# First layer norm moved into the self-attention block by chunks, moments of the second residual placed between VectorE's other work

### Which function is being tuned?

```python
x = x + attn(layernorm(x))            # 16 heads of 128, segments of 128 tokens, delta-rule memory, causal softmax
x = x + xattn(layernorm(x), ctx, ids) # latent queries and keys, 256 keys, window of 9, softmax
x = x + ffn(layernorm(x))             # Hadamard transform, 8-bit rounding, ternary weights, relu squared
...
def layernorm(x, eps=1e-05):
    m = jnp.mean(x, axis=-1, keepdims=True)
    v = jnp.var(x, axis=-1, keepdims=True)
    return (x - m) / jnp.sqrt(v + eps)
```

### Which lines change?

`layernorm_transposed` is gone. The loads of x (in parts of 2, 2, 4, 4 and 4 tiles), the moments, the normalisation and the turning move into `segment_attention`. Tiles 0 to 3 are turned ahead of the first projection, 4 to 7 between the projections of step 0, and 8 to 15 in step 0, between the projections of step 1. The turned tiles use the PSUM banks of the scores and the attention's output. The low parts of the first weights move from VectorE to GpSimd. The load of Wo into X waits until all 16 tiles are normalised. In `cross_attention` the `bn_stats` of single tiles stand at three places of the last pair's steps, `bn_aggr` follows in two parts (12 tiles and 4), and so do root and refinement (before: four parts each).

```diff
+def span(n, parts):
+    return slice(n * TILES // parts, (n + 1) * TILES // parts) if isinstance(parts, int) else slice(*parts[n])
...
-def layernorm_transposed(nc, X, x_loaded, x_loads, ident, tag, hi, lo):
...
+        X_PARTS = (0, 2), (2, 4), (4, 8), (8, 12), (12, 16)
+        xn = sb("xn", [P, 2, D])
...
+        def turned_bank(t):
+            return (s_ps if t < 8 else ad_ps)[t % 2]
...
         @block.sync
+            load_x(0)
+            sp.dma_start(ident[:, :], d["ident"]).then_inc(ident_loaded, 16)
+            load_x(1)
+            for n in "qk":
+                sp.dma_start(w_raw[n][:, :], d["w" + n][0]).then_inc(raw_loaded[n], 16)
+            load_x(2)
+            sp.dma_start(w_raw["v"][:, :], d["wv"][0]).then_inc(raw_loaded["v"], 16)
             sp.dma_start(mask[:, :], d["causal"]).then_inc(consts_loaded, 16)
             sp.dma_start(betas[:, :], d["betas"]).then_inc(consts_loaded, 16)
-            sp.dma_start(X[:, :, :], d["wo"]).then_inc(wo_loaded, 16)
+            load_x(3)
+            load_x(4)
...
+            sp.wait_ge(xn_ready, TILES)
+            sp.dma_start(X[:, :, :], d["wo"]).then_inc(wo_loaded, 16)
...
         @block.scalar
+            root(act, S, 0, X_PARTS)
+            leading(0)
+            root(act, S, 1, X_PARTS)
+            leading(1)
+            first_weight("q")
+            leading(2)
+            first_weight("k")
+            leading(3)
+            root(act, S, 2, X_PARTS)
+            first_weight("v")
+            project(0, Q, (0,))
+            leading(4)
+            project(0, Q, (1,))
+            leading(5)
+            leading(6)
...
+            project(0, K, (0,))
+            leading(7)
+            project(0, K, (1,))
+            root(act, S, 3, X_PARTS)
+            root(act, S, 4, X_PARTS)
+            project(0, V)
...
-                if nxt:
+                if is_start(g):
+                    for t, (kind, j) in zip((8, 10, 12, 14), ((Q, 0), (Q, 1), (K, 0), (None, None))):
+                        leading(t)
+                        leading(t + 1)
+                        if kind is not None:
+                            project(1, kind, (j,))
+                elif nxt:
...
         @block.vector
+            def normalize(t):
+                dve.tensor_scalar(xn[:, t % 2, :], X[:, t, :], mv[:, t:t + 1, 0], rstd[:, t:t + 1],
+                                  ALU.subtract, ALU.mult).then_inc(xn_ready, 1)
+            def trailing(t):
+                dve.wait_ge(hi_written, t + 1)
+                dve.tensor_tensor(of_tile(xT[1], t), r3(turned_bank(t)[:, :], P), of_tile(xT[0], t).bitcast(F32),
+                                  ALU.subtract).then_inc(lo_written, 1)
+            moments(dve, X, S, x_loaded, 0, X_PARTS)
+            inverse_root(dve, S, 0, X_PARTS)
+            normalize(0)
+            normalize(1)
+            moments(dve, X, S, x_loaded, 1, X_PARTS)
+            inverse_root(dve, S, 1, X_PARTS)
+            trailing(0)
+            normalize(2)
+            trailing(1)
+            normalize(3)
+            moments(dve, X, S, x_loaded, 2, X_PARTS)
+            trailing(2)
+            inverse_root(dve, S, 2, X_PARTS)
+            normalize(4)
+            trailing(3)
+            normalize(5)
+            moments(dve, X, S, x_loaded, 3, X_PARTS)
...
+            def finish(t):
+                trailing(t)
+                if t + 2 < TILES:
+                    normalize(t + 2)
...
+                if start:
+                    finish(8)
+                    finish(9)
                 dve.wait_ge(den_done, g + 1)
...
                 dve.tensor_tensor(linear[:, :], lin_ps[:, :], rec[:, :], ALU.mult).then_inc(lin_ready, 1)
+                if start:
+                    finish(10)
+                    finish(11)
                 if nxt:
                     sigma(g + 1, Q)
+                    if start:
+                        finish(12)
+                        finish(13)
                     sigma(g + 1, K, (0,))
+                if start:
+                    finish(14)
+                    finish(15)
...
         @block.tensor
+            def turn_tile(t):
+                pe.wait_ge(xn_ready, t + 1)
+                if t >= 2:
+                    pe.wait_ge(lo_written, t - 1)
...
-            for kind in (Q, K, V):
-                project(0, kind, 0)
+            for t in range(CT):
+                turn_tile(t)
+            pe.wait_ge(lo_written, CT)
+            project(0, Q, 0, (0,))
+            turn_tile(4)
+            project(0, Q, 0, (1,))
+            turn_tile(5)
+            turn_tile(6)
+            project(0, K, 0, (0,))
+            turn_tile(7)
+            project(0, K, 0, (1,))
+            project(0, V, 0)
...
+                if start:
+                    pe.wait_ge(lo_written, 2 * CT)
+                    for t, (kind, j) in zip((8, 10, 12, 14), ((Q, 0), (Q, 1), (K, 0), (None, None))):
+                        turn_tile(t)
+                        turn_tile(t + 1)
+                        if kind is not None:
+                            project(1, kind, 0, (j,))
...
 # cross_attention, VectorE
+        NORMAL_PARTS = (0, TILES - CT), (TILES - CT, TILES)
...
+                last = is_at(p, PAIRS - 1) and not is_at(c, 0)
+                if last and c >= 2:
+                    statistics_of((CT * c - 6,))
                 reciprocal(g, CT - 1)
...
                 for b in range(2):
+                    if last and c >= 2 and b == 1:
+                        statistics_of((CT * c - 5,))
...
+                if last:
+                    statistics_of((CT * c - 4, CT * c - 3))
...
-                if is_at(p, PAIRS - 1) and not is_at(c, 0):
-                    normal_terms(before)
...
-            for c in range(CHUNKS):
-                if c == CHUNKS - 1:
-                    output(STEPS - 1, c, range(CT))
-                    normal_terms(c)
-                inverse_root(dve, S, c, CHUNKS)
+            statistics_of((10, 11))
+            variances(0)
+            output(STEPS - 1, CHUNKS - 1, range(2))
+            inverse_root(dve, S, 0, NORMAL_PARTS)
+            output(STEPS - 1, CHUNKS - 1, (2, 3))
+            statistics_of(range(TILES - CT, TILES))
+            variances(1)
+            inverse_root(dve, S, 1, NORMAL_PARTS)
```

More of the change, by code:

```diff
@@ L86, in statistics @@
     return S
+def span(n, parts):
+    return slice(n * TILES // parts, (n + 1) * TILES // parts) if isinstance(parts, int) else slice(*parts[n])
 def moments(dve, X, S, x_loaded, n, parts):
-    tiles = range(n * TILES // parts, (n + 1) * TILES // parts)
+    at = span(n, parts)
+    tiles = range(at.start, at.stop)
     if x_loaded is not None:
@@ L98, in moments @@
         dve.bn_aggr(S["mv"][:, t, :], S["st"][:, t, :]).then_inc(S["aggr_done"], 1)
-    at = slice(tiles[0], tiles[-1] + 1)
     dve.wait_ge(S["aggr_done"], at.stop)
@@ L104, in inverse_root @@
 def inverse_root(dve, S, n, parts):
-    at = slice(n * TILES // parts, (n + 1) * TILES // parts)
+    at = span(n, parts)
     std, rstd, done = S["std"][:, at], S["rstd"][:, at], S["rstd_ready"]
@@ L220, in both @@
             return pair[0][index], pair[1][index]
+        X_PARTS = (0, 2), (2, 4), (4, 8), (8, 12), (12, 16)
+        mv, rstd = sb("mv", [P, TILES, 2]), sb("rstd", [P, TILES])
+        S = statistics(nc, ctx, "l1_", mv, rstd)
+        xn = sb("xn", [P, 2, D])
+        x_loaded = [sem(f"x_loaded{i}") for i in range(len(X_PARTS))]
+        ident_loaded = sem("ident_loaded")
+        xn_ready, turned_ready = sem("xn_ready"), sem("turned_ready")
+        hi_written, lo_written = sem("hi_written"), sem("lo_written")
         ones = sb("ones", [P, P])
@@ L323, in seg, with of_tile @@
             return ap.rearrange("p (b s t) -> p b s t", b=2, s=2)[:, :, s, :]
+        def turned_bank(t):
+            return (s_ps if t < 8 else ad_ps)[t % 2]
+        def of_tile(x, t):
+            return x[:, t // CT, :, t % CT * P:(t % CT + 1) * P]
         def of_pair(h, b):
@@ L331, in _, with load_x @@
         def _(sp):
+            def load_x(i):
+                at = span(i, X_PARTS)
+                sp.dma_start(X[:, at, :], d["x"][at.start * P:at.stop * P, :].rearrange("(t p) n -> p t n", p=P)
+                             ).then_inc(x_loaded[i], 16)
+            load_x(0)
[5 more added lines that the diff above has]
+            sp.dma_start(w_raw["v"][:, :], d["wv"][0]).then_inc(raw_loaded["v"], 16)
             sp.dma_start(mask[:, :], d["causal"]).then_inc(consts_loaded, 16)
             sp.dma_start(betas[:, :], d["betas"]).then_inc(consts_loaded, 16)
-            sp.dma_start(X[:, :, :], d["wo"]).then_inc(wo_loaded, 16)
+            load_x(3)
+            load_x(4)
             def store(g):
@@ L458, in make_zq @@
                                    ALU.subtract).then_inc(zq_ready, 1)
+            for i, n in enumerate("qkv"):
+                hi, lo = (x[:, :, :].rearrange("p a b -> p (a b)") for x in w[n])
+                pool.wait_ge(w_hi, i + 1)
```

(116 more changed lines are left out.)

2 lines of the change are left out of this document (removed).

### What did one profiled run look like?

One profiled execution on the slowest core, in us unless ns is written; L12 is line 12 of the kernel. 1 busy time (PEld: TensorE's weight loads), 2 busy tenths in 40 slices (PEclk: granted clock), 3 DMA queues, 4 the chain that ended last, 5 costly groups with the idle time before them and its releaser, 6 DMA issues. The chain is left out here.

```text
span 1958.2 us, 32258 instructions
## 1 busy us (share of the span) xinstructions
PE 1802.3 (92%) x10709; PEld 1541.0 (79%) x10722; DVE 1165.9 (60%) x3051; ACT 960.1 (49%) x2313; POOL 608.3 (31%) x533
## 2 busy tenths in 40 slices
PE   4999999999999999789996899999999999857886
PEld 2889899989899999768885778888888888745663
DVE  7344545454545454476662577777777777755885
ACT  3454545454545454453331455545455455426773
POOL 0232323232323232283000243443434334313431
PEclk9999999999999999989997899999999999978997
DMA  4302020202020202134442501011010110000000
GB/s 153 131 33 81 32 80 32 80 32 80 32 80 32 80 32 92 49 120 127 129 129 89 206 15 51 11 51 46 13 48 11 51 46 16 22 0 1 28 27 33
DMA packets 43857, 117.64 MB, mean 60 GB/s; under 512 B 5408, under 2 KB 7328, under 8 KB 42656
## 3 DMA queue, kind: packets, MB, share of 16 engines
q1 hardware_dynamic: 43808, 117.02, 17.5%
HBM read 77.15 MB, written 31.46 MB: 55 GB/s over the span
## 5 line engine op out<-in xcount | busy, mean ns | idle before, releaser
L1326 POOL TENSOR_TENSOR head_raw<-head_raw,x_rr 128x512 f32<-128x512 f32 x128 | 133.4, 1042 | 261.7 <-DVE x_rr L1424 261.7
L614 DVE CUSTOM_DVE_ANT_0 a_prob<-a_s,a_mask 128x128 f32<-128x128 f32 x256 | 59.1, 286 | 197.6 <-PE a_s L724 195.7
L1362 ACT ACTIVATE head_raw<-head_raw,x_nb 128x256 f32<-128x256 f32 x256 | 128.3, 502 | 85.6 <-DVE x_nb L1450 79.8
L57 PE MATMUL a_bank<-a_wv_hi,xT_hi 128*128 128x256 f32 x512 | 145.8, 285 | 0.0
L59 PE MATMUL a_bank<-a_wv_hi,xT_lo 128*128 128x256 f32 x512 | 143.5, 280 | 0.0
L58 PE MATMUL a_bank<-a_wv_lo,xT_hi 128*128 128x256 f32 x512 | 142.6, 278 | 0.0
L407 POOL TENSOR_TENSOR a_prob<-a_prob,a_rr 128x512 f32<-128x512 f32 x64 | 66.7, 1043 | 235.0 <-DVE a_rr L626 235.0
L492 ACT ACTIVATE a_e<-a_bank 128x256 f32<-128x256 f32 x128 | 49.1, 383 | 169.9 <-PE a_bank L59 169.9
L1579 PE MATMUL x_s<-x_lat,x_qr 128*128 128x256 f32 x512 | 113.0, 303 | 20.7 <-DMA x_qr<-x_rot_swap 15.1
L512 ACT ACTIVATE a_prob<-a_prob,a_nb 128x128 f32<-128x128 f32 x256 | 99.2, 389 | 59.0 <-DVE a_nb L619 59.0
L1445 DVE CUSTOM_DVE_ANT_0 head_raw<-x_s,t_mask 128x256 f32<-128x256 f32 x256 | 98.4, 422 | 38.8 <-PE x_s L59 36.6
(11 more groups left out here) (286 smaller groups left out, 5697.6 us busy)
## 6 DMA issues: line engine op xcount, KB each, us to landing
attT<-a_att SPq DMA_DIRECT2D x32, 512.0 KB, 2.7
head_raw<-attT SPq DMA_DIRECT2D x16, 1024.0 KB, 6.0
head_raw<-in_xw SPq DMA_DIRECT2D x8, 1024.0 KB, 7.1
x_qr<-x_rot_swap SPq DMA_DIRECT2D x128, 64.0 KB, 2.0
latents<-a_parts_of_seq SPq DMA_DIRECT2D x8, 768.0 KB, 5.0
x_lat<-latents SPq DMA_DIRECT2D x4, 1536.0 KB, 9.9
X<-in_x SPq DMA_DIRECT2D x4, 1024.0 KB, 8.9
raw_q<-in_wq SPq DMA_DIRECT2D x8, 512.0 KB, 5.9
```

The source lines that it names most:

```text
L57: pe.matmul(out, lh, rh, start=first, stop=False)
L614: ins = dve.tensor_tensor_reduce(prob[:, h, t, :], s_ps[h][:, t * P:(t + 1) * P], mask[:, :], 1.0, -3e38, ALU.add, ALU.max, mx[:, h, t:t + 1])
L1326: pool.tensor_tensor(prob[:, t], prob[:, t], rr[:, t, :].unsqueeze(2).to_broadcast([P, 2, KEYS]), ALU.mult).then_inc(p_ready, 1)
L1362: ins = act.activation(prob[:, t, h, :], prob[:, t, h, :], ACT.Exp, bias=nb[:, t, h:h + 1], scale=X_SCALE, accum_out=rs[:, t, h:h + 1])
```

### How long did it take before?

| what | value |
|---|---|
| time, median of 3 runs | 1959.4 us |
| time of the profiled execution | 1959.95 us |
| its span, first to last instruction | 1958.2 us |
| mean granted TensorE clock | 0.972 |
| TensorE matmul busy | 1802.3 us (92%) |
| VectorE busy | 1165.9 us (60%) |
| ScalarE busy | 960.1 us (49%) |
| GpSimd busy | 608.3 us (31%) |
| TensorE busy in 10 to 20, 20 to 30, 30 to 40 us | 4.40, 6.25, 5.45 us |
| VectorE busy in the same stretches | 9.31, 9.80, 8.90 us |
| TensorE and VectorE busy in 50 to 60 us | 10.00 and 1.77 us |

### Faster or slower?

Run time went down by 0.92%.

The changed kernel takes 1942.8 us, the median of 4 executions (1938.08, 1939.99, 1945.94 and 1945.60), against 1959.72 us before: a ratio of 0.9908 with a 95% interval from 0.9889 to 0.9926. It is faster by 16.9 us. The profiled execution is the one of 1938.08 us; its span is 1936.0 us against 1958.2, a difference of 22.2 us. So what is read from the two traces adds up to more than the medians differ by; the two executions near 1945.8 us had a mean granted TensorE clock of 0.969 and 0.970, the other two 0.973.

A forecast was written before the change was run, and what follows sets the result against it. TensorE was taken to bound the kernel, busy 92% of the span. Gains of 11.5 us (opening), 5.4 us (end of cross-attention) and 4.4 us (last steps) sum to 21.3 us, so 1938 us from 1959.4, range 1930 to 1949.

The forecast's parts named there:

- the first projection would start near 20.5 us: Opening: with VectorE's start put at about 5 us, the first projection starts near 20.5 us, 24.7 us earlier than before.
- the opening's VectorE work: Ahead of the first projection: eight tiles' moments, three rounds of aggregate, root and refinement, five normalisations, four splits, together 15.5 us.
- the twelve tiles turned in TensorE's stream: Given back from the opening's gain: twelve tiles turned inside TensorE's stream at 0.52 us each, 6.2 us.
- TensorE would wait 2 us in the first projections: First projections: 2 us of waits for next tiles, with only two normalised buffers and handoffs behind other engines' work.
- it would wait 5 us in step 0: First step: 5 us of TensorE waits for tiles passing VectorE and ScalarE behind evictions, exponentials and reciprocals.
- the net gain of the opening: Opening: the 24.7 us earlier start less turned tiles and waits, put at a net gain of 11.5 us.
- the wait term: Opening: TensorE's waits for normalised tiles, 2 us in the first projections and 5 us in the first step.
- the end of cross-attention would gain 5.4 us: Last output tiles: 3.4 us less wait and 2 us from keeping the matmul rate, together 5.4 us.
- the last steps would gain the 4.4 us of waiting for score maxima: Last cross-attention steps: two TensorE waits of 2.2 us behind moments go once these fill VectorE's pauses, 4.4 us.
- The way to a slower kernel that was named: First 60 us: every handoff leaves TensorE slower, about 20 us, and waits double by 7 us, about 1965 us; slower: 0.02.

### Why was the prediction right, and which term was mis-sized?

The change makes the kernel faster because TensorE no longer stands idle in three places: ahead of the first projection, in the last steps of cross-attention, and ahead of its last output tiles. The cause is an order on VectorE, which no longer has work ahead of what TensorE waits for, and it has two halves of about the same size. The opening: the first projection starts at 24.2 us instead of 45.2, since eight tiles' moments and four turned tiles stand ahead of it and not sixteen, and the other tiles are prepared under the projections; 8.6 us of these 21 are left at the last self-attention scores. With the opening changed alone the kernel took 1951.4 us, 6.3 us less than before (ratio 0.9961, 0.9941 to 0.9982). The moments of the second residual: 4.3 us in the cross-attention steps and 5.5 us at their end. With these changed alone it took 1946.7 us, 11.0 us less than before (0.9933, 0.9909 to 0.9956). The moments are the larger half in both measures, though the two intervals overlap; the forecast had the opening as the larger (11.5 us against 9.8).

Forecast were 1938 us and a gain of 21.3 us; measured were 1942.8 us and 16.9 us by the medians, 22.2 us in the profiled executions. Of these 22.2 us the change accounts for 8.6 + 4.3 + 5.5 = 18.4 us by landmarks. Another 2.5 us lie between the two attentions, where the executions differ by whether a small cast of GpSimd gets through between sixteen subtractions of VectorE (they take 12.83 us) or is held for 13.6 us (they take 9.72 us); with both halves in place either happens, so these 2.5 us are not shown to be the change's. The last 1.3 us lie behind the cross-attention and are not explained.

- That the first projection would start near 20.5 us was wrong: it started at 24.24. This is the mis-sized term: the opening's VectorE work, put at 15.5 us with each operation at the duration it has in the kernel before, where GpSimd is idle in that stretch. The change also moves the low parts of the first weights to GpSimd, and three of VectorE's operations beside its 2.34 us subtractions took 2.67, 1.54 and 2.48 us instead of 0.54, 0.17 and 0.54, 5.4 us more. With these subtractions back on VectorE, one of them (1.2 us) in the chain, the first projection started at 20.0 us and the whole self-attention ended 3.7 us earlier. Without the 5.4 us the chain would have ended at 18.8 us, below the forecast, because the first tiles were in SBUF at 4.19 us and not at the 5 us assumed; the remaining 0.9 us is spread over small terms that were counted too high. The Trainium skill, page "SBUF — State Buffer", section "Who interferes with whom", says that `tensor_scalar` in a two-port mode, and any VectorE operation with two SBUF inputs against GpSimd's reads, contend with GpSimd, and that the second to come waits for the other's whole instruction. The trace agrees in the ends: each held operation ended 0.02 to 0.28 us after the subtraction beside it. On who came first it agrees for two of the three; the first normalisation is recorded as starting at 11.64 us, 0.05 us ahead of the subtraction, while the VectorE operation ahead of it still ran to 11.72 us.
- That the twelve tiles turned in TensorE's stream would cost 6.2 us, at 0.52 us each, came out at about 6.1 us, but not at one price. The four in the first projections need no wait. Two of them hold the stream for 0.79 us (31.94 to 32.73), and the matmul behind them is followed after 0.32 us and not 0.23, together 0.44 us a tile. The eight in step 0 cost 0.54 us each beside their waits, since a tile that stands by itself behind a wait takes 0.66 us. The 1.03 us for eight transposes, from which the 0.52 us were taken, is the busy time of a pipelined group whose tail overlaps what follows, so the agreement is in part luck.
- That TensorE would wait 2 us in the first projections was wrong, it waited for nothing there: from the first projection to the scores of step 0 it is 20.3 us against 19.0 before, 1.8 us for four turned tiles less 0.5 us because the slower pace ended after eight matmuls and not after eleven. That it would wait 5 us in step 0 was about right, 4.1 us in four waits, the longest of 2.96 us, and some 1.4 us at the slower pace behind it. The reason given, evictions, exponentials and reciprocals ahead of the tiles, was shown too: with ScalarE taking tiles 8 and 9 ahead of the exponentials the first wait fell to 0.21 us, and 1.66 us of waiting appeared behind VectorE's reciprocals.
- So the net gain of the opening was 8.6 us up to the last self-attention scores (9.0 us with it alone), not 11.5: the start was 3.7 us late, the waits 2.9 us shorter than the 7 us forecast, and 0.9 us of slower pace and 1.2 us behind step 0 were in no term. That the wait term was too high made up for most of the late start, which is luck. The last 1.2 us arise in the 31 steps behind step 0, which take 728.3 us in the changed kernel against 727.1 before, and 728.1 or 728.2 in the three other kernels with the new opening. The waits show nothing there; why is left open.
- That the end of cross-attention would gain 5.4 us was right: 34.1 us from the last scores to the first Hadamard matmul became 28.6 us. TensorE's wait fell from 4.06 to 0.39 us (0.7 forecast) and the matmuls kept their 0.23 us pace, as forecast. A wait for GpSimd at the start of this stretch rose from 0.28 to 1.21 us. Alone, the moments gave 5.6 us here.
- That the last steps would gain the 4.4 us of waiting for score maxima was right: the cross-attention steps gained 4.3 us, and 4.8 us with the moments alone, where 0.2 us of that wait was left. The number is right by terms that offset each other. In the kernel before, the second of the two waits was also followed by the slower pace (granted clock 0.54 from 1708.7 to 1712.4 us), which cost about 1.2 us. So 5.6 us were removed and 1.3 us came back in the same steps, 0.7 us of it in longer waits for a transfer; the rest is not found. With the opening changed alone the slower pace is gone as well, and these steps last as long as before (632.4 and 632.3 us).
- The way to a slower kernel that was named, every handoff at the slower pace, happened once in step 0 and cost about 1.4 us: five matmuls started 0.38 to 0.57 us apart, and one turned tile took 0.77 us. In the first projections the faster pace was reached after eight matmuls, by the distances of their starts (the granted clock reads 1.00 all through that stretch), and the turned tiles did not break it.

### What carries over to other kernels?

When work is moved to an engine that was idle, the durations of its neighbours on VectorE are no longer those of the old trace: look up which of them read two tensors from SBUF or run as `tensor_scalar` from SBUF to SBUF, and add up to the length of the GpSimd instruction beside each. Look at it from the other side too: a short GpSimd operation beside a long run of VectorE's can be held for the whole run. In the profile such an operation is simply long and busy, so compare it with its twins by form. A prologue that is spread over a loop's first step needs, at each handoff, an order on every engine that serves it: moving it ahead on ScalarE alone passed the wait on to VectorE. And the price of a small group in TensorE's stream is what it moves the matmuls behind it by, not its busy time: 0.44 us for a turned tile inside the stream here, 0.66 us for one that stands behind a wait.

### What did the runs show of the hardware?

- Even an addition on 128x4, 0.17 us by itself, took 1.54 us beside GpSimd's 128x1024 subtraction, and in the second stretch where GpSimd works, three more small VectorE operations on 128x4 took 0.92, 0.54 and 1.10 us beside GpSimd's 1.04, 0.61 and 1.27 us. `bn_aggr` (0.36 us for four) was not held.
- GpSimd is held as well: a cast on 128x16 that takes 0.33 to 0.65 us in three kernels took 13.58, 13.76 and 13.98 us in the three others, beside VectorE's sixteen subtractions on 128x512 and the two longer ones behind them; it was not let in between them, and ended 0.05 us after the last where it took 13.58 us.
- TensorE's matmul pace fell from 0.23 to 0.43 us per 128x512 after an idle time of 2.96 us in one kernel (granted clock 0.52 behind it) and of 1.66 us, with 0.40 us more shortly behind, in another (0.52 as well), while 1.41 us of idle ahead of the last output tiles left it at 0.23 us. 512 columns in 0.43 us are 1.2 GHz, the lower of the two levels.
- The length of one idle time does not decide it. In the kernel before, 2.21 us of idle in the last steps of cross-attention were followed by the slower pace (granted clock 0.54); 2.20 us at the same place with the opening changed alone, and 2.14 and 2.32 us elsewhere in the kernel before, were not.
